# Late transposes, earlier second normalisation and half-height weight products in a decoder layer

**Trace summary.** One profiled execution on the slowest core, in us unless ns is written; L12 is line 12 of the kernel. 1 busy time (PEld: TensorE's weight loads), 2 busy tenths in 40 slices (PEclk: granted clock), 3 DMA queues, 4 the chain that ended last, 5 costly groups with the idle time before them and its releaser, 6 DMA issues.

```text
span 288.3 us, 6304 instructions
## 1 busy us (share of the span) xinstructions
PE 251.7 (87%) x2146; PEld 227.8 (79%) x2146; DVE 206.0 (71%) x518; ACT 173.6 (60%) x547; POOL 134.2 (47%) x202
## 2 busy tenths in 40 slices
PE   8878989996998999999798896699969999799791
PEld 7656779985887878888587785599959998799691
DVE  5865856777676886677775678848897769876862
ACT  2457676775784768877588655257635775344351
POOL 4113643524381247632758533576626545552432
PEclk9999999999999999999999999579995999999996
DMA  5990015255157002300305003400000000000000
GB/s 166 232 260 2 12 29 158 82 122 156 49 140 245 0 3 84 87 0 2 84 15 155 2 5 88 144 21 2 2 3 2 22 2 0 20 1 2 10 10 18
DMA packets 24999, 17.58 MB, mean 61 GB/s; under 512 B 4286, under 2 KB 24008, under 8 KB 24392
## 3 DMA queue, kind: packets, MB, share of 16 engines
q1 hardware_dynamic: 23352, 16.66, 22.1%
q10 hardware_dynamic: 1616, 0.53, 0.9%
HBM read 11.69 MB, written 5.25 MB: 59 GB/s over the span
## 4 chain that ended last, share of the span: by engine, by line
PE 44%; DVE 23%; ACT 10%; issue 7%; DMA 7%; POOL 6%; SPq 1%; ACTq 1%; POOLq 0%; DVEq 0%
PE bank L1251 8%; PE bank L1032 8%; PE bank L1034 7%; PE bank L1033 7%; ACT EX L638 5%; PE bank L1235 5%; PE bank L1038 3%; DVE PTs L924 2%; DVE SG L866 2%; DMA WQ<-in_L_attn_Wq 2%; DMA QP<-q_rows 2%; PE bank L1208 2%; PE bank L1120 2%; DVE NMX L847 2%; POOL EX L488 1%
## 5 line engine op out<-in xcount | busy, mean ns | idle before, releaser
L488 POOL TENSOR_TENSOR EX<-EX,RCP 128x512 f32<-128x512 f32 x32 | 33.5, 1048 | 74.7 <-DVE RCP L972 74.6
L638 ACT ACTIVATE EX<-bank,NMX 128x128 f32<-128x128 f32 x128 | 45.1, 368 | 12.3 <-DVE NMX L847 12.1
L1251 PE MATMUL bank<-WD,HT 128*128 128x128 f32 x256 | 37.5, 292 | 3.6 <-ACT WY L631 3.1
L596 ACT ACTIVATE Th<-bank 128x512 fp32r<-128x512 f32 x32 | 19.1, 598 | 31.3 <-PE bank L1034 31.0
L1251 PEld LDWEIGHTS bank<-WD,HT 128*128 128x128 f32 x256 | 33.5, 204 | 4.2 <-issue 3.5
L618 ACT ACTIVATE SG<-bank 128x512 f32<-128x512 f32 x32 | 19.2, 599 | 27.2 <-PE bank L1034 27.1
L1235 PE MATMUL bank<-VP,PTs 128*128 128x128 f32 x256 | 34.6, 278 | 0.0
L866 DVE SCALAR_TENSOR_TENSOR SG<-SG,bank 128x512 f32<-128x512 f32 x32 | 21.8, 682 | 17.0 <-ACT SG L618 17.0
L497 POOL TENSOR_TENSOR Z<-WY,Z 128x256 f32<-128x256 f32 x28 | 20.5, 732 | 26.8 <-ACT WY L631 26.6
L1235 PEld LDWEIGHTS bank<-VP,PTs 128*128 128x128 f32 x256 | 31.1, 192 | 0.0
L631 ACT ACTIVATE WY<-bank,WT 128x128 f32<-128x128 f32 x64 | 19.9, 367 | 15.8 <-DVE WT L832 14.2
(11 more groups left out here) (177 smaller groups left out, 761.2 us busy)
## 6 DMA issues: line engine op xcount, KB each, us to landing
k_rows<-KT SPq DMA_DIRECT2D x12, 192.0 KB, 2.6
KP<-k_rows SPq DMA_DIRECT2D x4, 576.0 KB
q_rows<-QT SPq DMA_DIRECT2D x12, 192.0 KB, 2.4
QP<-q_rows SPq DMA_DIRECT2D x4, 576.0 KB
GUD<-in_L_ffn_gate_w SPq DMA_DIRECT2D x4, 256.0 KB, 5.5
GUD<-in_L_ffn_up_w SPq DMA_DIRECT2D x4, 256.0 KB, 4.5
GUD<-in_L_ffn_down_w SPq DMA_DIRECT2D x4, 256.0 KB, 4.6
WV<-in_L_attn_Wv SPq DMA_DIRECT2D x1, 512.0 KB, 10.7
```

The lines of the kernel that those rows point to most:

```text
L488: g.tensor_tensor(e, e, RCP[:, n % 4, :, None].broadcast_to([P, HU, P]), ALU.mult).then_inc(s["p_norm"], 1)
L638: ins = a.activation(EX[:, n % 3, j * P:(j + 1) * P], bank[S_BANK[n % 2]][:, j * P:(j + 1) * P], ACT.Exp, bias=NMX[:, n % 4, j:j + 1], acc ...
L1251: ins = mm(to[:, h2 * D:(h2 + 1) * D], HT[:, f % 2, i, h2 * P:(h2 + 1) * P], WD[:, e, i, :], start=i == 0, stop=i == 1)
```

**Old kernel.**

| | before |
|---|---|
| time, median of 3 runs (lowest to highest) | 290.52 us (287.26 to 398.17) |
| profiled execution: its own time, its span | 290.39 us, 288.3 us |
| TensorE busy, share of the span | 251.7 us, 87% |
| VectorE busy | 206.0 us, 71% |
| ScalarE busy | 173.6 us, 60% |
| GpSimd busy | 134.2 us, 47% |
| TensorE in the chain that ended last | 44% of the span |

**Computes.**

```python
q, k, v = heads(LN(x) * gamma + beta, Wq, Wk, Wv)         # 16 heads of 64
x = LN(x + concat(softmax(q k^T / 8) v) @ Wo)             # self-attention
Q = x in 16 heads of 8, scaled by 8 ** -0.5
kmem, vmem = split(ctx, 2)                                # 8 x 128 keys, 128 + 128 features
x = LN(x + softmax(Q kmem^T + b + mask(seq_len)) vmem)    # cross-attention
p = top 2 of softmax(x @ router_w.T), scaled to sum 1     # 8 experts, inner width 256
x = LN(x + sum_e p_e * (silu(x gate_e^T) * (x up_e^T)) down_e^T)
```

**Modification.** Transposes of QTN and X2 stand behind the value products at the end of TensorE's step (and their read-outs late on ScalarE and VectorE). The statistics of Y and the making of QTN are one step later. GpSimd forms the cross-attention sums at the head of its step, ahead of the self-attention normalisation; statistics, X2, its transpose, the router and the routing weights come one to two steps earlier, the experts begin one step earlier, the last layer norm of all groups but the last begins a step later against the experts. The weight products no longer multiply by block-diagonal matrices of 128 rows padded with zeros: four products of 64 rows and 128 columns fill two banks, half of each, so that there are eight items of each kind in place of four.

```diff
 PT_LAG, PV_LAG = 2, 3
-F0 = NU + 3
+F0 = NU + 2
...
-X2_STEP = lambda b: PXS_STEP(b) + 3
-RT_STEP = lambda g: X2_STEP(GB * g + 1) + 2
+X2_STEP = lambda b: PXS_STEP(b) + 2
+RT_STEP = lambda g: X2_STEP(GB * g + 1) + 1
 XV_STEP = lambda g: UG * g + Y_STEP(0) + 3
+END_STEP = lambda g: F0 + E * (g + 1) + (1 if g == NG - 1 else 2)
...
     -1: [],
-    0: [("m", 2), ("wv", 0)],
-    1: [("wk", 3), ("wq", 3), ("o", 0)],
-    2: [("m", 3), ("xt", 1)],
-    3: [("o", 1)],
+    0: [("m", 4), ("m", 5), ("wv", 0)],
+    1: [("wk", 3), ("wq", 3), ("o", 0), ("o", 1)],
+    2: [("m", 6), ("m", 7), ("xt", 1)],
+    3: [("o", 2), ("o", 3)],
     4: [("wv", 1)],
-    5: [("o", 2)],
-    6: [("o", 3)],
+    5: [("o", 4), ("o", 5)],
...
     return out + [("w", i) for i in range(NW) if W_STEP(i) == n]
+
+
+def late_items(n):
+
+    return [("qt", g) for g in range(NG) if Q_STEP(g) + 1 == n] + [("x2t", b) for b in range(B) if X2_STEP(b) == n]
 
...
-BEFORE = [("wk", 0), ("wq", 0), ("xt", 0), ("m", 0), ("wk", 1), ("wq", 1), ("t", 0), ("t", 1), ("m", 1), ("wk", 2),
-          ("wq", 2)]
+BEFORE = [("wk", 0), ("wq", 0), ("xt", 0), ("m", 0), ("m", 1), ("wk", 1), ("wq", 1), ("t", 0), ("t", 1), ("m", 2),
+          ("m", 3), ("wk", 2), ("wq", 2)]
...
         WVT = at("WVT", 156, [P, 8, D])
-        WQBD = at("WQBD", 160, [P, 8, 2, D])
-        WOBD = at("WOBD", 168, [P, 8, 2, D])
+        WQT = at("WQT", 160, [P, 8, D])
+        WOC = at("WOC", 168, [P, 8, D])
...
 
+        def heads(i):
+
+            u, j = divmod(i, 2)
+            return slice(HU * u + j, HU * u + HU, 2)
...
-                             wo.rearrange("(c j p) n -> j p c n", j=2, p=DH)[j]).then_inc(s["wo_in"], 16)
+            sp.dma_start(WOC[:, :, :], wo.rearrange("(c p) n -> p c n", p=P)).then_inc(s["wo_in"], 16)
...
+                for b in range(B):
+                    if PXS_STEP(b) + 1 == n:
+
+                        pool.wait_ge(s["px_read"], b + 1)
+                        part = lambda p: PXS[:, b % 2, :, p * XH:(p + 1) * XH]
+                        num = NUM[:, :].rearrange("q (h d) -> q h d", h=H)
+                        link(g.tensor_tensor(num, part(1), part(2), ALU.add))
+                        link(g.tensor_tensor(num, num, part(0), ALU.add))
+                        pool.wait_ge(s["num_done"], b + 1)
+                        link(g.tensor_tensor(num, num, XR[:, :, None].broadcast_to([P, H, XH]), ALU.mult))
+                        if b >= 2:
+                            pool.wait_ge(s["x2_normed"], b - 1)
+                        g.tensor_tensor(Y2[:, b % 2, :], NUM[:, :], X1[:, b, :], ALU.add).then_inc(s["sums_added"], 1)
                 for grp in range(NG):
...
-                    if X2_STEP(b) == n:
-
-                        pool.wait_ge(s["var_ready"], b + 1)
-                        g.tensor_tensor(TRS[:, b % 2:b % 2 + 1], TVE[:, b % 2:b % 2 + 1], HALF[:, 0:1],
-                                        ALU.pow).then_inc(s["rstd_ready"], 1)
...
                                     (Z if e else X2)[:, bs, :], ALU.add).then_inc(s["y_acc"], 1)
+                for b in range(B):
+                    if X2_STEP(b) - 1 == n:
+
+                        pool.wait_ge(s["var_ready"], b + 1)
+                        g.tensor_tensor(TRS[:, b % 2:b % 2 + 1], TVE[:, b % 2:b % 2 + 1], HALF[:, 0:1],
+                                        ALU.pow).then_inc(s["rstd_ready"], 1)
...
-                a.activation(Mh[:, HU * u:HU * u + HU, :], shared("m", u)[:, :].rearrange("p (h d) -> p h d", h=HU),
+                a.activation(Mh[:, heads(u), :], shared("m", u)[:, 0:2 * D].rearrange("p (h d) -> p h d", h=2),
                              ACT.Copy).then_inc(s["mh_done"], 1)
...
-                dve.wait_ge(s["wq_zeroed"], 1)
-                for j in range(2):
-                    ins = v.tensor_scalar(WQBD[DH * j:DH * j + DH, 2 * u:2 * u + 2, j, :],
-                                          shared("wq", u)[DH * j:DH * j + DH, 0:2 * D].rearrange("p (c d) -> p c d", c=2),
-                                          float(DH) ** -0.5, None, ALU.mult)
-                ins.then_inc(s["wq_done"], 1)
+                v.tensor_scalar(WQT[:, 2 * u:2 * u + 2, :], shared("wq", u)[:, 0:2 * D].rearrange("p (c d) -> p c d", c=2),
+                                float(DH) ** -0.5, None, ALU.mult).then_inc(s["wq_done"], 1)
 
             def product_low(u):
-                hs = slice(HU * u, HU * u + HU)
+                hs = heads(u)
                 dve.wait_ge(s["mh_done"], u + 1)
-                v.tensor_tensor(Ml[:, hs, :], shared("m", u)[:, :].rearrange("p (h d) -> p h d", h=HU),
+                v.tensor_tensor(Ml[:, hs, :], shared("m", u)[:, 0:2 * D].rearrange("p (h d) -> p h d", h=2),
                                 Mh[:, hs, :].bitcast(F32), ALU.subtract).then_inc(s["ml_done"], 1)
...
                     v.scalar_tensor_tensor(gated, gated, 1.0, g_bank(f)[:, :], ALU.add, ALU.mult).then_inc(s["gated"], 1)
+                for grp in range(NG):
+                    if Y_STEP(grp) + 1 == n:
+
+                        dve.wait_ge(s["y_added"], grp + 1)
+                        for half in range(GB):
+                            ins = v.bn_stats(YST[:, half, :], Y[:, half, :])
+                        link(ins)
+                        for half in range(GB):
+                            ins = v.bn_aggr(YMV[:, half, :], YST[:, half, :])
+                        link(ins)
+                        v.tensor_scalar(YVE[:, :], YMV[:, :, 1], EPS, None, ALU.add).then_inc(s["var_y"], 1)
+                    if Q_STEP(grp) + 1 == n:
+
+                        dve.wait_ge(s["rstd_y"], grp + 1)
+                        if grp:
+                            dve.wait_ge(s["qt_full"], grp)
+                        for half in range(GB):
+                            v.tensor_scalar(QTN[:, half, :].rearrange("t (d h) -> t h d", h=H),
+                                            Y[:, half, :].rearrange("t (h d) -> t h d", h=H), YMV[:, half, 0:1],
+                                            YRS[:, half:half + 1], ALU.subtract, ALU.mult).then_inc(s["x_normed"], 1)
                 for kind, i in setup_items(n - 1):
                     if kind == "xt":
...
                     v.tensor_copy(PTs[:, k % 3, :], shared("pt", k)[:, :]).then_inc(s["pt_done"], 1)
+                for b in range(B):
+                    if X2_STEP(b) == n:
+
+                        dve.wait_ge(s["rstd_ready"], b + 1)
+                        v.tensor_scalar(X2[:, b, :], Y2[:, b % 2, :], TMV[:, b % 2, 0:1], TRS[:, b % 2:b % 2 + 1],
...
-                            dve.wait_ge(s["qt_full"], grp)
-                        for half in range(GB):
...
-                        dve.wait_ge(s["rstd_ready"], b + 1)
-                        v.tensor_scalar(X2[:, b, :], Y2[:, b % 2, :], TMV[:, b % 2, 0:1], TRS[:, b % 2:b % 2 + 1],
-                                        ALU.subtract, ALU.mult).then_inc(s["x2_normed"], 1)
                 for m in range(NU):
                     if ST_STEP(m) + 1 == n and by_dve(m):
...
                                         ALU.add).then_inc(s["y_added"], 1)
-                        dve.wait_ge(s["y_added"], grp + 1)
-                        for half in range(GB):
-                            ins = v.bn_stats(YST[:, half, :], Y[:, half, :])
-                        link(ins)
-                        for half in range(GB):
-                            ins = v.bn_aggr(YMV[:, half, :], YST[:, half, :])
-                        link(ins)
-                        v.tensor_scalar(YVE[:, :], YMV[:, :, 1], EPS, None, ALU.add).then_inc(s["var_y"], 1)
...
-                    if F0 + E * (grp + 1) + 1 == n:
+                    if END_STEP(grp) == n:
...
+                    if END_STEP(grp) + 1 == n:
                         dve.wait_ge(s["dve_link"], chain[0])
...
 
-            def weight_product(to, u, wt, bd):
-                for j in range(2):
-                    c = 2 * u + j
-                    ins = mm(to[:, 2 * D * j:2 * D * (j + 1)], wt[:, c, :],
-                             bd[:, c, :, :].rearrange("p j d -> p (j d)"), start=True, stop=True)
-                return ins
+            def weight_products(kind, i, wt, other, full):
+
+                to = room(kind, i), room(kind, i + 1)
+                for half in range(2):
+                    for j in range(2):
+                        c, r = i + half, slice(DH * j, DH * j + DH)
+                        ins = mm(to[j][:, D * half:D * half + D], wt[r, c, :], other[r, c, :], start=True, stop=True)
+                        if half:
...
-                    pe.wait_ge(s["ml_done"], u + 1)
+                    pe.wait_ge(s["ml_done"], 2 * u + 2)
...
             def setup(kind, i):
+                if kind in ("m", "o"):
+                    if i % 2 == 0 and kind == "m":
+                        pe.wait_ge(s["wkt_done"], i // 2 + 1)
+                        pe.wait_ge(s["wq_done"], i // 2 + 1)
```

(130 more changed lines are left out.)

**Predicted.** TensorE was taken to carry the kernel, busy 251.7 of 288.3 us, leaving idle time and lower-clock stretches to win. 290.5 - 8.9 (waits) - 2 (clock) - 1 (weight products) + 2 (new waits) = 280.6 us, range 273 to 288.5.

**Outcome.** Run time went up by 6.1%.

| | after |
|---|---|
| time, median of 4 runs (lowest to highest) | 306.62 us (305.49 to 309.0) |
| time before, measured along with it | 290.37 us |
| ratio after to before, 95% interval | 1.0608 (1.0495 to 1.0722) |
| profiled execution: its own time, its span | 305.49 us, 303.6 us |
| TensorE busy, share of the span | 258.0 us, 85% |

Among the experiments, the traced execution of the kernel with the transpose one step later is a slow one (290.05 us; its other runs took 283.88 to 286.23).

A forecast was written before the change was run, and what follows sets the result against it.

The forecast's parts named there:

- a gain of 4 of the 5.4 us of waits for X2: TensorE's waits at the transpose of X2: moving it to the step's end was to win 4 of 5.4 us.
- 2.4 of 4.8 us: TensorE's waits for QTN: only 2.4 us won, since queries go through DRAM and TensorE already waits 2.6 us for them.
- 2.5 of 3.1 us: TensorE's waits for scaled expert outputs WY: routing weights brought forward were to win 2.5 of 3.1 us.
- the term of 2 us for new waits: Counted against the change: 2 us of new waits on the four rotating banks and at the scores.
- A gain of 2 us was counted for shorter gaps: Lower-clock slices, two right after the thin stretch between attention and experts: shorter gaps save 2 us of about 9.
- 1 us was counted in all: Half-size weight products, three times in the chain: 1 us won, partly given back on ScalarE by evacuations cut in two.
- the 0.4 of the estimate: Each half-size weight product was to take perhaps 0.4 of 0.87 us.
- The way to a slower kernel that was named: Late transposes delay the DRAM round trip, clock drops, banks wait, no gain: about 302 us; slower had chance 0.08.
- the DRAM round trip of the queries, 8 us: Slower case: transposes standing last delay the queries' DRAM round trip by about 2 us in each of four groups.
- the clock's part of it: Slower case: a new gap drops the clock for one more slice, 3.6 us of work.

**Why the prediction was wrong.**

The prediction was 280.6 us, faster; measured were 306.62 against 290.37, slower by 6.1% (ratio 1.0608, interval 1.0495 to 1.0722).

**The main cause.** The change puts the transpose of X2 into the step in which VectorE makes X2, at the end of a chain: GpSimd's sum Y2, VectorE's statistics of it, then in VectorE's order the gate product and HT (before the experts, a copy for self-attention), and only then X2. TensorE, which runs its list in order, stops at the transpose until VectorE has come through, and the down products behind it stop too. Its waits for X2 rose from 5.4 to 21.1 us. With the transpose put back one step later (and the router, which needs it), and all else of the change kept, the kernel took 285.8 us: 20.8 us less than with it, and 1.5% less than the kernel before. With the late transpose alone put into the kernel before, the time rose from 289.7 to 299.7 us. HT also needs TensorE's products of its step, but VectorE waited for them 0.2 us in the whole kernel, against 4.9 us for GpSimd in front of the statistics: the length of the chain made the wait, not HT waiting for TensorE.

**The step that failed.** The prediction counted a gain of 4 of the 5.4 us of waits for X2, because the transpose moves to the end of TensorE's step. It read the waits of the kernel before as those of an operand made in the same step that transposes it; but there both transposes, of X2 and of QTN, stood one step behind the making, and it is the change that puts them into one step. A place at the end of the step makes up for that with an operand made early in the other engine's step; X2 is made late in it. X2 moved forward by one step and its transpose by almost two, so the step between them was spent. Here 15.7 us of wait came in place of 4 won. That two things add up was also missed: the chain to X2 was shortened at the same time. With one step more ahead of X2, the transpose still in X2's step, the kernel took 295.2 us, and with X2 made ahead of the gate product and HT 297.6. So 11.4 of the 20.8 us came back with a longer chain and 9.0 with an earlier place in VectorE's step; these gains may overlap and are not a sum.

**The waits for the query rows QTN.** The prediction counted 2.4 of 4.8 us and feared that the DRAM round trip would take back the rest. They fell to 1.0, and the wait for the queries from DRAM, 2.6 us, left the list. QTN is now made early in VectorE's step, ahead of HT and the copies, and its transpose stands late in TensorE's; that this order is the reason is argued from the kernel, as no run took the part of QTN alone. In the kernel before with only X2's transpose late, the wait for QTN was still 4.8 us.

**The waits for the scaled outputs WY.** 2.5 of 3.1 us were counted; they are gone from the list. That this is due to earlier routing weights is not shown: they were gone as well in the kernel before with only the transpose of X2 late, where the weights come in their old step and TensorE itself is later. Against it stands a new wait of 3.7 us for Y, where the second expert, one step earlier, uses the PSUM bank of the last self-attention group; the term of 2 us for new waits had the banks and the scores in mind, not this.

**The clock.** A gain of 2 us was counted for shorter gaps. The gaps became longer and more frequent, and the mean granted clock fell from 0.962 to 0.934. Of the 15.3 us that the span grew, TensorE's busy time took 6.2 (251.75 to 257.99 us) and its idle time 9.1. The busy time rose in the stage of the experts (102.6 us after 170 us, against 95.9 after 173.3 us before), at a mean clock of 0.88 in place of 0.91. Behind one wait of 3.5 us, at 232 us, the clock averaged 0.58 for 4.1 us, mostly 1.2 GHz, and was then 1.00 again. The Trainium skill, "TensorE: Matmul & The Clock Gate", section "What's actually happening", says that the throttled clock is the default state and that activity releases it; the trace agrees: the lower clock stood behind the wait and gave way under work. Such waits did not lower the mean in every kernel: with the late transpose alone in the kernel before, TensorE waited 17.0 us for X2 and the traced mean clock stayed 0.962.

**The weight products.** One pair of items takes 0.71 us at the start in place of 1.03 to 1.09 for one old item; 1 us was counted in all. That is 0.32 to 0.38 us an item, near the 0.4 of the estimate. The last step of self-attention runs 3.6 us earlier, so the whole of the change up to there pays, but no run took the products alone, and how much of it is theirs is open.

**The way to a slower kernel that was named.** About 302 us was near the measured time, but by luck: it rested on the DRAM round trip of the queries, 8 us, and the wait for the queries left the list; the clock's part of it did show. Its terms, 8, 3.6 and 2 us on 290.5, also add up to 304 rather than 302.

**What to carry to other kernels.**

When a consumer is moved into the step in which its operand is made, even to the end of it, look where in the other engine's step the operand is made and how long the chain up to it is. If that chain ends after the consumer's engine has done its other work of the step, leave the step between them: here that alone was worth 20.8 us. A wait that the profile puts at 5.4 us is no upper bound of what moving it can cost, because the work behind it waits too, and the clock can fall after it (here to 0.58 for 4.1 us after one wait of 3.5 us).

**What the runs showed of the hardware.**

VectorE's 128x128 float32 normalisation of X2 took 0.34 us at its shortest and, in three of eight cases, 1.51 to 1.99 us beside a GpSimd subtraction of 128x512 (1.14 us); at 234 us it ended 0.09 us after GpSimd's instruction did. The Trainium skill, "GPSIMD Engine Reference", section "8. Key points", says that GpSimd shares its SBUF interfaces with VectorE and contends with some of its instructions; the trace agrees, with a factor of 4 to 6 for this one. With GpSimd's deviation moved back to the head of its step, X2 had a median of 0.37 us in place of 0.59, and the kernel was no faster (308.2 us against 306.6): a lengthened instruction in front of a wait need not be what sets the wait.
